# Two-layer graph attention on one core: normalised attention of layer 2 kept in PSUM, in the bank where rows are turned, with the low half of hT computed between the guard's steps

## Chip, cores and metric

One core of a Trainium2 chip. The metric is the device time of one execution in microseconds (us). The five engines are called PE (matmul; PEld is its weight load), DVE (VectorE), ACT (ScalarE), POOL (GpSimd) and SP (which only issues DMAs here).

## The reference

64 graphs of 128 nodes and 384 features pass through two attention layers with 12 heads of 32. Each layer normalises the rows, applies a ReLU, projects, attends inside the graph and adds the result to its input:

```
h = relu(layernorm(x));  x = x + L0(h, adj)
  L0: q,k,v = h@Wq+bq, h@Wk+bk, h@Wv+bv
      scores = q.k/sqrt(32) + beta*adj, masked where adj <= 0; out = softmax(scores) @ v
h = relu(layernorm(x));  x = x + L1(h, adj)
  L1: q,k,v = h@Wq.T, h@Wk.T, h@Wv.T + bv
      scores = q.k/sqrt(384) + 2*adj; rows of scores that are all zero give p = 0
      out = (softmax(scores) @ v) @ Wo.T + bo
```

## The kernel before

Every float32 factor is split into a high and a low float16 half, and a product is three matmuls (high*high, high*low, low*high). One loop over steps t runs as a software pipeline: 128 passes (graph k = 0 to 63 in the first layer, k = 64 to 127 the same graphs in the second), one entering in each step. All engines walk the same steps, each with its instructions in an order written out by hand in its `step(t)`, and semaphores alone tie them together. The constants LOAD ... STORE say by how many steps a stage runs ahead of or behind t. In a step of the second layer (t from 64 to 127):

- **PE**: `project_values(t)` into bank `ps_v`; `project(t, 0)` into `ps_qk`; `score(t-4)`; `project(t, 1)` again into `ps_v`, so it first waits until `values_low(t)` has read that bank (`s_vals`); `attend(t-7)` into `ps_o`; `project_out(t-9)` into `ps_qk`; `turn_rows(t+5)`, three transposes into `ps_turn` (L994 to L1003).
- **ACT**: `rows_high(t+4)` reads `ps_turn` and writes the high half of hT (L521); then `normal_rows`, `qk_high(t, 0)`, `values_high(t)`, `attn_high(t-8)` (L587), `qk_high(t, 1)` (L550, which waits for `project(t, 1)`), and the exponentials and high halves of graph t-5.
- **DVE**: `reciprocals(t-8)` (L751 to L758), `normalise(t-8)` (L772), `values_low(t)` (L684), `rows_low(t+4)` (L674: reads `ps_turn` and the high half from `rows_high`), `qk_low(t, 0)`, `attn_low(t-8)` (L779), `statistics`, `qk_low(t, 1)`, `aggregate`, then twelve heads of scores and row maxima (L723) with `finish(t-9)` between them.
- **POOL**: `add_out_bias(t-7)` (L446), `shift(t-5)` (L398), `low_last(t-6)` (L417), `scaled_tops(t-5)` (L405), `low_first(t-6)` (L411), `make_bias(t)` (L434), `values_low(t-1)` (L440), and in every fourth step four short instructions of the row normaliser (L382 to L391).
- **SP**: loads, stores, and the transposing DMAs `turn_attn(t-8)` and `turn_probs`.

The guard is the rule for rows of zero scores. `reciprocals` makes the reciprocals of the row sums (L751), an is-zero flag times the sum into a corner of `ps_o` (L754, `zero_top`), and clears the reciprocal where the flag says so (L758). `normalise` multiplies `ps_o` by the reciprocals into `attn`, two buffers in SBUF. `attn_high` rounds it to float16 into `attn16`, and `attn_low` subtracts that from `attn`, both operands in SBUF:

```
nc.vector.tensor_tensor(attn16[:, k % 2, 1, :], attn[:, k % 2, :], attn16[:, k % 2, 0, :], ALU.subtract)
```

All eight PSUM banks are taken: four for scores, and `ps_qk`, `ps_v`, `ps_o`, `ps_turn`.

Of the kernel before, what the change touches and what calls it, by code (L numbers as in the profile page):

```python
# [50 lines left out]
def two_layers(nc, x, adj, weights, q_bias, k_bias, v_bias, beta, v1_bias, o_bias, out):  # L51
# [5 lines left out]
    with ExitStack() as ctx:  # L57
# [34 lines left out]
        adj_in = sb("adj_in", [P, 2, BG, P])  # L92
        bias = sb("bias", [P, 2, BG, P])
        scores = sb("scores", [P, RING, HEADS, P])
        top = sb("top", [P, RING, HEADS])
        log_top = sb("log_top", [P, RING, HEADS - SHIFTED])
        probs = sb("probs", [P, 2, 2, HEADS, P], F16)
        probsT = sb("probsT", [P, 2, 2, HEADS, P], F16)
        recip = sb("recip", [P, HEADS])
        attn = sb("attn", [P, 2, D])  # L100
        attn16 = sb("attn16", [P, 2, 2, D], F16)
        attnT = sb("attnT", [P, 2, 2, KT, P], F16)
        y = sb("y", [P, RING, D])
# [5 lines left out]
        ps_o = bank("ps_o")  # L109
        ps_turn = bank("ps_turn")  # L110
        zero_top = ps_o[:, HEADS * VW + 4:HEADS * VW + 4 + HEADS]
        hidden = ps_s[:, 0:2, UNITS * P:(UNITS + 1) * P]

        s_w = [sem(f"s_w{n}") for n in range(RING)]
# [225 lines left out]
        def _(pool):  # L340
# [53 lines left out]
            def shift(k):  # L394

                pool.wait_ge(s_top_first, k + 1)
                t = scores[:, k % RING, 0:SHIFTED]
                nc.gpsimd.tensor_tensor(t, t, top[:, k % RING, 0:SHIFTED].unsqueeze(2).to_broadcast([P, SHIFTED, P]),  # L398
                                        ALU.subtract).then_inc(s_shift, 1)

            def scaled_tops(k):

                pool.wait_ge(s_top_last, k + 1)
                pool.nop(nofuse=True)
                nc.gpsimd.tensor_scalar(log_top[:, k % RING, :], top[:, k % RING, SHIFTED:HEADS], -1.0,  # L405
                                        math.log(PSCALE), ALU.mult, ALU.add).then_inc(s_log_top, 1)

            def low_first(k):
# [92 lines left out]
        def _(act):  # L501
# [79 lines left out]
            def attn_high(k):  # L581

                act.wait_ge(s_attn, k + 1 - GRAPHS)
                if layer_of(k - 2) == 1:

                    act.wait_ge(s_attnT[k % 2], DMA * ((k - GRAPHS) // 2))
                nc.scalar.activation(attn16[:, k % 2, 0, :], attn[:, k % 2, :], ACT.Copy).then_inc(s_attn_hi, 1)  # L587

            act.wait_ge(s_consts, 4)
            nc.scalar.activation(one_exp[:, :], log_scale[:, :], ACT.Exp).then_inc(s_one_exp, 1)  # L590
# [57 lines left out]
        def _(dve):  # L648
# [70 lines left out]
            def scores_and_tops(k, first, last, ready):  # L719

                for h in range(first, last):
                    u, j = divmod(h, UNIT)
                    ins = nc.vector.tensor_tensor_reduce(  # L723
                        scores[:, k % RING, h, :], ps_s[:, j, P * u:P * (u + 1)], bias[:, k // BG % 2, k % BG, :],
                        SCALES[layer_of(k)], LOWEST, ALU.add, ALU.max, top[:, k % RING, h:h + 1])
                if ready is not None:
                    ins.then_inc(ready, 1)

# [18 lines left out]
            def reciprocals(k):  # L747

                dve.wait_ge(s_o, k + 1)
                sums = heads(ps_o[:, 0:HEADS * VW])[:, :, HD]  # L750
                nc.vector.reciprocal(recip[:, :], sums).then_inc(s_recip, 1)  # L751
                if layer_of(k) == 1:

                    nc.vector.scalar_tensor_tensor(zero_top, top[:, k % RING, :], 0.0, sums,  # L754
                                                   ALU.is_equal, ALU.mult).then_inc(s_guard, 1)
                    dve.wait_ge(s_recip, k + 1)
                    dve.wait_ge(s_guard, k - GRAPHS + 1)
                    nc.vector.scalar_tensor_tensor(recip[:, :], zero_top, all_equal[:, 0:1], recip[:, :],  # L758
                                                   ALU.is_lt, ALU.mult).then_inc(s_keep, 1)

            def normalise(k):

                if layer_of(k) == 1:
                    dve.wait_ge(s_keep, k - GRAPHS + 1)
                    dst, ready = attn[:, k % 2, :], s_attn
                else:
                    dve.wait_ge(s_recip, k + 1)
                    if k >= RING:

                        dve.wait_ge(s_store[k % RING], DMA * (k // RING))  # L770
                    dst, ready = y[:, k % RING, :], s_y
                nc.vector.tensor_tensor(heads(dst), heads(ps_o[:, 0:HEADS * VW])[:, :, 0:HD],  # L772
                                        recip[:, :].unsqueeze(2).to_broadcast([P, HEADS, HD]), ALU.mult) \
                    .then_inc(ready, 1)

            def attn_low(k):

                dve.wait_ge(s_attn_hi, k - GRAPHS + 1)
                nc.vector.tensor_tensor(attn16[:, k % 2, 1, :], attn[:, k % 2, :], attn16[:, k % 2, 0, :],  # L779
                                        ALU.subtract).then_inc(s_attn_lo, 1)  # L780

            def finish(k):
# [45 lines left out]
            def step(t):  # L828
# [40 lines left out]
                else:  # L869
                    if late is not None:  # L870
                        reciprocals(t - LATE)
                        normalise(t - LATE)
                    if layer_of(t) == 1:
                        values_low(t)
                    if layer_of(t + SPLIT) is not None:
                        rows_low(t + SPLIT)
                    if layer_of(t) == 1:
                        qk_low(t, 0)
                    if late == 1:
# [18 lines left out]
        def _(pe):  # L898
# [95 lines left out]
            def turn_rows(k):  # L994
# [5 lines left out]
                elif k > 2 * BG:  # L1000

                    pe.wait_ge(s_hT_lo, k)
                turn(h_rows[:, k % 2, :], turned(k)).then_inc(s_hT, 1)  # L1003

            def project_out(k):
# [72 lines left out]
```

## Time and profile before

| what | value |
|---|---|
| median of 3 runs | 1011.7 us (1011.29 to 1012.65) |
| profiled execution, its own time | 1012.64 us |
| its span, first to last instruction | 1010.9 us |
| busy, share of the span | PE 94%, POOL 90%, DVE 87%, ACT 86% |
| mean granted TensorE clock over the span | 0.977 |
| DMA busy share, largest queue | 90.8% |
| chain that ended last, by engine | PE 50%, POOL 26%, issue 7%, DVE 6%, DMA 6% |

A timeline row has the start in us, the duration in us, the engine, the line of the program, the operation, and output and input tiles; a bracket at its end says how long the engine idled before and what released it. Instructions of one engine overlap at their ends: the next one usually starts before the duration of the one ahead is over, so the pace of an engine is the distance between starts. A row with x9 stands for nine instructions in a run. The first steps of the second layer lie at about 440 us, the last at about 940 us; what follows is the pipeline running empty.

### The profile page before, as it was taken

How to read it: one execution, taken by the hardware profiler on the slowest of the kernel's cores; microseconds unless marked ns; L12 is line 12 of the kernel's file. 1: busy time of each engine (PE TensorE's matmuls, PEld its weight loads, DVE VectorE, ACT ScalarE, POOL GpSimd, SP SyncE). 2: the span in 40 equal slices, each digit the busy share in tenths (PEclk: the TensorE clock that was granted, in tenths of full speed). 3: DMA queues.
4: the chain of work that ended last, by engine and by line, in shares of the span. 5: the costliest groups of instructions: out<-in, count | busy, mean ns of one | idle time of the engine just before them, and what ended most of it. 6: DMA issues, size and time to landing. Idle time of an engine off the chain costs nothing.

```text
span 1010.9 us, 38471 instructions
## 1 busy us (share of the span) xinstructions
PE 946.9 (94%) x13696; PEld 618.4 (61%) x13696; DVE 880.5 (87%) x4428; ACT 870.2 (86%) x1865; POOL 907.4 (90%) x920
## 2 busy tenths in 40 slices
PE   4899999999999999998899999999999999999765
PEld 2456666666666666665556666666666666666432
DVE  5589999999989899987789999999999999989763
ACT  4599999999999999988788888888888888888660
POOL 3679999999999999999999999999999999999981
PEclk9999999999999999999999999999999999999877
DMA  8158999999999999999799999999999998987974
GB/s 288 55 106 176 194 191 191 200 200 186 181 191 202 175 203 186 186 193 159 151 180 184 186 166 189 181 181 194 167 194 182 179 191 174 161 169 151 174 157 110
DMA packets 510594, 179.00 MB, mean 177 GB/s; under 512 B 458306, under 2 KB 510404, under 8 KB 510404
## 3 DMA queue, kind: packets, MB, share of 16 engines
q1 hardware_dynamic: 510404, 176.56, 90.8%
q8 instruction: 109, 1.79, 0.8%
q14 instruction: 81, 0.66, 0.2%
HBM read 38.08 MB, written 25.17 MB: 63 GB/s over the span
## 4 chain that ended last, share of the span: by engine, by line
PE 50%; POOL 26%; issue 7%; DVE 6%; DMA 6%; SPq 3%; ACT 2%; POOLq 0%; DVEq 0%; ACTq 0%
PE ps_qk L912 19%; PE ps_v L912 17%; PE ps_o L990 7%; POOL probs L417 6%; POOL probs L411 6%; DMA probsT<-probs 5%; PE ps_s L974 4%; POOL scores L398 3%; PE ps_turn L903 2%; POOL vals L440 2%; DVE scores L723 2%; POOL xin L446 2%; DVE attn L779 1%; POOL rstd L387 1%; POOL y L423 1%
## 5 line engine op out<-in xcount | busy, mean ns | idle before, releaser
L723 DVE CUSTOM_DVE_ANT_0 scores<-ps_s,bias 128x128 f32<-128x128 f32 x1536 | 342.0, 285 | 0.0
L912 PE MATMUL ps_qk<-hT,w 128*128 128x512 f16 x1152 | 269.9, 379 | 3.4 <-DVE y L788 2.8
L557 ACT ACTIVATE scores<-scores,log_top 128x128 f32<-128x128 f32 x768 | 237.5, 392 | 6.9 <-POOL log_top L405 6.2
L411 POOL TENSOR_TENSOR probs<-scores,probs 128x768 f16<-128x768 f32 x128 | 214.0, 1672 | 5.5
L417 POOL TENSOR_TENSOR probs<-scores,probs 128x768 f16<-128x768 f32 x128 | 211.1, 1649 | 6.6 <-ACT probs L572 1.9
L912 PE MATMUL ps_v<-w,hT 128*128 128x384 f16 x1152 | 212.0, 330 | 2.5 <-issue 2.5
L398 POOL TENSOR_TENSOR scores<-scores,top 128x768 f32<-128x768 f32 x128 | 188.3, 1471 | 4.7 <-DVE top L723 4.7
L912 PEld LDWEIGHTS ps_qk<-hT,w 128*128 128x128 f16 x1152 | 112.1, 98 | 129.2 <-issue 8.2
L990 PE MATMUL ps_o<-vals,probsT 128*128 128x33 f16 x4608 | 137.8, 178 | 20.0 <-DMA probsT<-probs 16.8
L912 PEld LDWEIGHTS ps_v<-w,hT 128*128 128x128 f16 x1152 | 113.2, 99 | 69.9 <-issue 6.3
L990 PEld LDWEIGHTS ps_o<-vals,probsT 128*128 128x128 f16 x4608 | 129.0, 96 | 34.1 <-DMA probsT<-probs 27.6
L912 PE MATMUL ps_v<-hT,w 128*128 128x256 f16 x1116 | 143.0, 273 | 4.5 <-DVE vals L684 3.5
L723 DVE DVE_READ_ACCUMULATOR2_ANT top<- 128x1 f32 x1536 | 126.7, 82 | 0.1
L912 PEld LDWEIGHTS ps_v<-hT,w 128*128 128x128 f16 x1116 | 102.2, 98 | 39.9 <-DVE vals L687 9.5
L564 ACT ACTIVATE scores<-scores,log_scale 128x768 f32<-128x768 f32 x128 | 118.9, 929 | 5.0 <-POOL scores L398 4.9
L912 PE MATMUL ps_qk<-w,attnT 128*128 128x384 f16 x576 | 113.6, 346 | 4.1 <-DMA attnT<-attn 3.3
L572 ACT ACTIVATE probs<-scores 128x768 f16<-128x768 f32 x128 | 107.4, 839 | 2.2
L578 ACT ACTIVATE probs<-scores 128x768 f16<-128x768 f32 x128 | 106.2, 830 | 0.0
L974 PEld LDWEIGHTS ps_s<-qk 32*128 32x128 f16 x4608 | 65.8, 93 | 50.5 <-issue 50.5
L515 ACT ACTIVATE h_rows<-xin,neg_mean,rstd 128x384 f32<-128x384 f32 x128 | 89.2, 700 | 7.7 <-POOL neg_mean L391 7.6
L974 PE MATMUL ps_s<-qk 32*128 32x128 f16 x4608 | 87.7, 216 | 8.4 <-DVE top L723 8.4
L912 PEld LDWEIGHTS ps_qk<-w,attnT 128*128 128x128 f16 x576 | 54.2, 102 | 39.2 <-issue 9.8
(74 smaller groups left out, 1398.2 us busy)
## 6 DMA issues: line engine op xcount, KB each, us to landing
xin<-in_x_dram SPq DMA_DIRECT2D x64, 192.0 KB, 3.2
x<-y SPq DMA_DIRECT2D x64, 192.0 KB, 3.8
xin<-x SPq DMA_DIRECT2D x64, 192.0 KB, 3.5
out_dram<-y SPq DMA_DIRECT2D x64, 192.0 KB, 3.5
adj_in<-in_adj_dram SPq DMA_DIRECT2D x32, 256.0 KB, 3.8
probsT<-probs SPq DMA_TRANSPOSE x256, 4.0
scores<-in_L_gnn_Wv_dram SPq DMA_DIRECT2D x2, 576.0 KB, 6.8
scores<-in_L_gnn_Wq_dram SPq DMA_DIRECT2D x2, 576.0 KB, 7.4
```

What stands on the lines that cost most here:

```text
L398: nc.gpsimd.tensor_tensor(t, t, top[:, k % RING, 0:SHIFTED].unsqueeze(2).to_broadcast([P, SHIFTED, P]), ALU.subtract).then_inc(s_shift, 1)
L411: nc.gpsimd.tensor_tensor(probs[:, k % 2, 1, 0:SHIFTED], scores[:, k % RING, 0:SHIFTED], probs[:, k % 2, 0, 0:SHIFTED], ALU.subtract).then ...
L417: nc.gpsimd.tensor_tensor(probs[:, k % 2, 1, SHIFTED:HEADS], scores[:, k % RING, SHIFTED:HEADS], probs[:, k % 2, 0, SHIFTED:HEADS], ALU.su ...
L515: nc.scalar.activation(h_rows[:, k % 2, :], rows_of(k), ACT.Identity, bias=neg_mean[:, b, r:r + 1], scale=rstd[:, b, r:r + 1]).then_inc(s_ ...
L557: ins = nc.scalar.activation(t, t, ACT.Exp, bias=log_top[:, k % RING, j:j + 1])
L564: nc.scalar.activation(t, t, ACT.Exp, bias=log_scale[:, 0:1]).then_inc(s_exp_first, 1)
L572: nc.scalar.activation(probs[:, k % 2, 0, SHIFTED:HEADS], scores[:, k % RING, SHIFTED:HEADS, :], ACT.Copy) \
L578: nc.scalar.activation(probs[:, k % 2, 0, 0:SHIFTED], scores[:, k % RING, 0:SHIFTED, :], ACT.Copy) \
L723: ins = nc.vector.tensor_tensor_reduce(scores[:, k % RING, h, :], ps_s[:, j, P * u:P * (u + 1)], bias[:, k // BG % 2, k % BG, :], SCALES[l ...
L912: ins = nc.tensor.matmul(dst, stationary(a, t), moving(b, t), start=(row is None and t == 0 and n == 0), stop=(t == KT - 1 and n == 2))
L974: ins = nc.tensor.matmul(ps_s[:, j, P * u:P * (u + 1)], qk16[rows, b, 0, a, u, tokens], qk16[rows, b, 1, c, u, tokens], start=(n == 0), st ...
L990: ins = nc.tensor.matmul(ps_o[:, VW * h:VW * (h + 1)], probsT[:, k % 2, a, h, :], vals[:, k // BG % 2, k % BG, b, h, :], start=(m == 0), s ...
```

## The change

`attn` is no longer a pair of SBUF buffers but the first 384 columns of the bank `ps_turn`. Since that bank holds the turned rows of graph t+4 until `rows_high` and `rows_low` have read them, `rows_low(t+4)` moves ahead of `normalise(t-8)`: it now stands behind L754 and ahead of the guard's last step, which becomes a function of its own (`guard`). `turn_rows(t+5)` on PE waits for `attn_low(t-8)` in addition, `normalise` for the `attn_low` before it. `top` gets eight buffers for four. The first layer's steps keep their order.

```diff
--- before.py
+++ after.py
@@ -92,12 +92,11 @@
         adj_in = sb("adj_in", [P, 2, BG, P])
         bias = sb("bias", [P, 2, BG, P])
         scores = sb("scores", [P, RING, HEADS, P])
-        top = sb("top", [P, RING, HEADS])
+        top = sb("top", [P, 2 * RING, HEADS])
         log_top = sb("log_top", [P, RING, HEADS - SHIFTED])
         probs = sb("probs", [P, 2, 2, HEADS, P], F16)
         probsT = sb("probsT", [P, 2, 2, HEADS, P], F16)
         recip = sb("recip", [P, HEADS])
-        attn = sb("attn", [P, 2, D])
         attn16 = sb("attn16", [P, 2, 2, D], F16)
         attnT = sb("attnT", [P, 2, 2, KT, P], F16)
         y = sb("y", [P, RING, D])
@@ -109,6 +108,7 @@
         ps_o = bank("ps_o")
         ps_turn = bank("ps_turn")
         zero_top = ps_o[:, HEADS * VW + 4:HEADS * VW + 4 + HEADS]
+        attn = ps_turn[:, 0:D]
         hidden = ps_s[:, 0:2, UNITS * P:(UNITS + 1) * P]
 
         s_w = [sem(f"s_w{n}") for n in range(RING)]
@@ -395,14 +395,14 @@
 
                 pool.wait_ge(s_top_first, k + 1)
                 t = scores[:, k % RING, 0:SHIFTED]
-                nc.gpsimd.tensor_tensor(t, t, top[:, k % RING, 0:SHIFTED].unsqueeze(2).to_broadcast([P, SHIFTED, P]),
+                nc.gpsimd.tensor_tensor(t, t, top[:, k % (2 * RING), 0:SHIFTED].unsqueeze(2).to_broadcast([P, SHIFTED, P]),
                                         ALU.subtract).then_inc(s_shift, 1)
 
             def scaled_tops(k):
 
                 pool.wait_ge(s_top_last, k + 1)
                 pool.nop(nofuse=True)
-                nc.gpsimd.tensor_scalar(log_top[:, k % RING, :], top[:, k % RING, SHIFTED:HEADS], -1.0,
+                nc.gpsimd.tensor_scalar(log_top[:, k % RING, :], top[:, k % (2 * RING), SHIFTED:HEADS], -1.0,
                                         math.log(PSCALE), ALU.mult, ALU.add).then_inc(s_log_top, 1)
 
             def low_first(k):
@@ -584,7 +584,7 @@
                 if layer_of(k - 2) == 1:
 
                     act.wait_ge(s_attnT[k % 2], DMA * ((k - GRAPHS) // 2))
-                nc.scalar.activation(attn16[:, k % 2, 0, :], attn[:, k % 2, :], ACT.Copy).then_inc(s_attn_hi, 1)
+                nc.scalar.activation(attn16[:, k % 2, 0, :], attn, ACT.Copy).then_inc(s_attn_hi, 1)
 
             act.wait_ge(s_consts, 4)
             nc.scalar.activation(one_exp[:, :], log_scale[:, :], ACT.Exp).then_inc(s_one_exp, 1)
@@ -722,7 +722,7 @@
                     u, j = divmod(h, UNIT)
                     ins = nc.vector.tensor_tensor_reduce(
                         scores[:, k % RING, h, :], ps_s[:, j, P * u:P * (u + 1)], bias[:, k // BG % 2, k % BG, :],
-                        SCALES[layer_of(k)], LOWEST, ALU.add, ALU.max, top[:, k % RING, h:h + 1])
+                        SCALES[layer_of(k)], LOWEST, ALU.add, ALU.max, top[:, k % (2 * RING), h:h + 1])
                 if ready is not None:
                     ins.then_inc(ready, 1)
 
@@ -751,32 +751,37 @@
                 nc.vector.reciprocal(recip[:, :], sums).then_inc(s_recip, 1)
                 if layer_of(k) == 1:
 
-                    nc.vector.scalar_tensor_tensor(zero_top, top[:, k % RING, :], 0.0, sums,
+                    nc.vector.scalar_tensor_tensor(zero_top, top[:, k % (2 * RING), :], 0.0, sums,
                                                    ALU.is_equal, ALU.mult).then_inc(s_guard, 1)
-                    dve.wait_ge(s_recip, k + 1)
-                    dve.wait_ge(s_guard, k - GRAPHS + 1)
-                    nc.vector.scalar_tensor_tensor(recip[:, :], zero_top, all_equal[:, 0:1], recip[:, :],
-                                                   ALU.is_lt, ALU.mult).then_inc(s_keep, 1)
+
+            def guard(k):
+
+                dve.wait_ge(s_recip, k + 1)
+                dve.wait_ge(s_guard, k - GRAPHS + 1)
+                nc.vector.scalar_tensor_tensor(recip[:, :], zero_top, all_equal[:, 0:1], recip[:, :],
+                                               ALU.is_lt, ALU.mult).then_inc(s_keep, 1)
 
             def normalise(k):
 
+                sums, r = heads(ps_o[:, 0:HEADS * VW])[:, :, 0:HD], recip[:, :].unsqueeze(2).to_broadcast([P, HEADS, HD])
                 if layer_of(k) == 1:
+
                     dve.wait_ge(s_keep, k - GRAPHS + 1)
-                    dst, ready = attn[:, k % 2, :], s_attn
+                    if layer_of(k - 1) == 1:
+
+                        dve.wait_ge(s_attn_lo, k - GRAPHS)
+                    nc.vector.tensor_tensor(heads(attn), sums, r, ALU.mult).then_inc(s_attn, 1)
                 else:
                     dve.wait_ge(s_recip, k + 1)
                     if k >= RING:
 
                         dve.wait_ge(s_store[k % RING], DMA * (k // RING))
-                    dst, ready = y[:, k % RING, :], s_y
-                nc.vector.tensor_tensor(heads(dst), heads(ps_o[:, 0:HEADS * VW])[:, :, 0:HD],
-                                        recip[:, :].unsqueeze(2).to_broadcast([P, HEADS, HD]), ALU.mult) \
-                    .then_inc(ready, 1)
+                    nc.vector.tensor_tensor(heads(y[:, k % RING, :]), sums, r, ALU.mult).then_inc(s_y, 1)
 
             def attn_low(k):
 
                 dve.wait_ge(s_attn_hi, k - GRAPHS + 1)
-                nc.vector.tensor_tensor(attn16[:, k % 2, 1, :], attn[:, k % 2, :], attn16[:, k % 2, 0, :],
+                nc.vector.tensor_tensor(attn16[:, k % 2, 1, :], attn, attn16[:, k % 2, 0, :],
                                         ALU.subtract).then_inc(s_attn_lo, 1)
 
             def finish(k):
@@ -869,11 +874,14 @@
                 else:
                     if late is not None:
                         reciprocals(t - LATE)
+                    if layer_of(t + SPLIT) is not None:
+                        rows_low(t + SPLIT)
+                    if late == 1:
+                        guard(t - LATE)
+                    if late is not None:
                         normalise(t - LATE)
                     if layer_of(t) == 1:
                         values_low(t)
-                    if layer_of(t + SPLIT) is not None:
-                        rows_low(t + SPLIT)
                     if layer_of(t) == 1:
                         qk_low(t, 0)
                     if late == 1:
@@ -1000,6 +1008,9 @@
                 elif k > 2 * BG:
 
                     pe.wait_ge(s_hT_lo, k)
+                if layer_of(k - TURN - LATE) == 1:
+
+                    pe.wait_ge(s_attn_lo, k - TURN - LATE + 1 - GRAPHS)
                 turn(h_rows[:, k % 2, :], turned(k)).then_inc(s_hT, 1)
 
             def project_out(k):
```

**DVE, one step of the second layer.** The rows are instructions in program order with the semaphores that each waits on; `hT` of L674 is the low half of the turned rows, `vals` of L684 frees `ps_v`. Before:

```order
L751 RECIPROCAL recip<-ps_o 128x12 [waits s_o]
L754 SCALAR_TENSOR_TENSOR ps_o<-top,ps_o 128x12
L758 SCALAR_TENSOR_TENSOR recip<-ps_o,all_equal,recip 128x12 [waits s_guard,s_recip]
L772 TENSOR_TENSOR attn<-ps_o,recip 128x384 [waits s_keep]
L684 TENSOR_TENSOR vals<-ps_v,v_row 128x384 [waits s_v_lo,s_v]
L674 SCALAR_TENSOR_TENSOR hT<-ps_turn,hT 128x3x128 [waits s_hT_hi]
L701 TENSOR_TENSOR qk<-ps_qk,qk 128x512 [waits s_qk_hi]
L779 TENSOR_TENSOR attn<-attn 128x384 [waits s_attn_hi]
```

And of the change:

```order
L751 RECIPROCAL recip<-ps_o 128x12 [waits s_o]
L754 SCALAR_TENSOR_TENSOR ps_o<-top,ps_o 128x12
L674 SCALAR_TENSOR_TENSOR hT<-ps_turn,hT 128x3x128 [waits s_hT_hi]
L761 SCALAR_TENSOR_TENSOR recip<-ps_o,all_equal,recip 128x12 [waits s_guard,s_recip]
L773 TENSOR_TENSOR ps_turn<-ps_o,recip 128x384 [waits s_attn_lo,s_keep]
L684 TENSOR_TENSOR vals<-ps_v,v_row 128x384 [waits s_v_lo,s_v]
L701 TENSOR_TENSOR qk<-ps_qk,qk 128x512 [waits s_qk_hi]
L784 TENSOR_TENSOR attn<-ps_turn,attn 128x384 [waits s_attn_hi]
```

L674 with its wait for ACT's high half has moved from behind `vals` to three places ahead of it; the last row now reads PSUM.

**PE, from project(t, 1) to turn_rows of the same step,** of the change (before, the rows are the same with lines 8 lower, and the first transpose waits for two semaphores):

```order
L920 MATMUL ps_v<-hT,w 128x256 [waits s_vals]
L920 MATMUL ps_v<-hT,w 128x256 x8
L998 MATMUL ps_o<-vals,probsT 128x33 [waits s_attn,s_v_lo,s_probsT1]
L998 MATMUL ps_o<-vals,probsT 128x33 x35
L920 MATMUL ps_qk<-w,attnT 128x384 [waits s_qk_lo,s_attnT1]
L920 MATMUL ps_qk<-w,attnT 128x384 x8
L911 MATMUL ps_turn<-ident,h_rows 128x128 [waits s_attn_lo,s_hT_lo,s_h]
L911 MATMUL ps_turn<-ident,h_rows 128x128 x2
```

No instruction of PE has moved; the transposes have the one new wait, `s_attn_lo`.

## Rows read from the trace of the kernel before

**Rows 1.** Windows, 600 to 700 us: busy us of PE, PEld, DVE, ACT, POOL; PEclk; DMA.

```profile
600.00:700.00 100.00, 98.58 (x1386) 64.16 (x1387) 94.40 (x452) 86.96 (x187) 95.47 (x100) 1.00 1.00 183
```

**Rows 2.** Groups by line, 600 to 900 us: the low half of attn (busy, mean).

```profile
L779 DVE TENSOR_TENSOR attn<-attn 128x384 f16<-128x384 f32 x37 | 37.7, 1020 | 3.0
```

**Rows 3.** Timeline, 698 to 731 us: POOL and L779 (start, duration, engine, line).

```profile
698.39 1.65 POOL L417 TENSOR_TENSOR probs<-scores,probs 128x768 f16<-128x768 f32 x1
...
700.12 0.46 POOL L405 TENSOR_SCALAR log_top<-top 128x6 f32<-128x6 f32 x1
...
707.77 0.56 DVE L779 TENSOR_TENSOR attn<-attn 128x384 f16<-128x384 f32 x1
...
707.91 1.93 POOL L411 TENSOR_TENSOR probs<-scores,probs 128x768 f16<-128x768 f32 x1
...
715.15 0.20 POOL L405 TENSOR_SCALAR log_top<-top 128x6 f32<-128x6 f32 x1
715.43 1.65 POOL L411 TENSOR_TENSOR probs<-scores,probs 128x768 f16<-128x768 f32 x1
715.57 1.92 DVE L779 TENSOR_TENSOR attn<-attn 128x384 f16<-128x384 f32 x1
...
724.61 0.39 POOL L405 TENSOR_SCALAR log_top<-top 128x6 f32<-128x6 f32 x1
...
730.31 1.66 POOL L417 TENSOR_TENSOR probs<-scores,probs 128x768 f16<-128x768 f32 x1
```

**Rows 4.** Timeline, one regular step of layer 2: DVE, PE and ACT around values_low.

```profile
705.57 0.55 DVE L684 TENSOR_TENSOR vals<-ps_v,v_row 128x384 f32<-128x384 f32 x1
...
706.82 1.16 PE L912 MATMUL ps_v<-hT,w 128*128 128x256 f16 x9
...
710.19 0.49 PE L903 MATMUL ps_turn<-ident,h_rows 128*128 128x128 f32 x3
...
712.37 0.16 DVE L754 SCALAR_TENSOR_TENSOR ps_o<-top,ps_o 128x12 f32<-128x12 f32 x1
712.49 0.47 ACT L521 ACTIVATE hT<-ps_turn 128x384 f16<-128x384 f32 x1
712.64 0.23 DVE L758 SCALAR_TENSOR_TENSOR recip<-ps_o,all_equal,recip 128x12 f32<-128x12 f32 x1
...
712.90 0.56 DVE L772 TENSOR_TENSOR attn<-ps_o,recip 128x384 f32<-128x384 f32 x1
713.38 0.55 DVE L684 TENSOR_TENSOR vals<-ps_v,v_row 128x384 f32<-128x384 f32 x1
...
713.84 0.55 DVE L674 SCALAR_TENSOR_TENSOR hT<-ps_turn,hT 128x384 f16<-128x384 f32 x1
```

**Rows 5.** Timeline, two places where the waiter stood ready: rows_low, and PE.

```profile
449.98 0.47 ACT L521 ACTIVATE hT<-ps_turn 128x384 f16<-128x384 f32 x1
450.48 0.56 DVE L674 SCALAR_TENSOR_TENSOR hT<-ps_turn,hT 128x384 f16<-128x384 f32 x1 [0.34 <-ACT hT L521]
...
722.50 0.55 DVE L684 TENSOR_TENSOR vals<-ps_v,v_row 128x384 f32<-128x384 f32 x1
...
723.09 0.88 PEld L912 LDWEIGHTS ps_v<-hT,w 128*128 128x128 f16 x9 [0.24 <-DVE vals L684]
```

**Rows 6.** Timeline, values_low of graphs 64, 72, 80 and 120, one per step.

```profile
442.71 0.55 DVE L684 TENSOR_TENSOR vals<-ps_v,v_row 128x384 f32<-128x384 f32 x1
...
504.41 0.56 DVE L684 TENSOR_TENSOR vals<-ps_v,v_row 128x384 f32<-128x384 f32 x1 [1.76 <-POOL vals L440]
...
570.30 0.55 DVE L684 TENSOR_TENSOR vals<-ps_v,v_row 128x384 f32<-128x384 f32 x1
...
890.13 0.55 DVE L684 TENSOR_TENSOR vals<-ps_v,v_row 128x384 f32<-128x384 f32 x1
```

**Rows 7.** Chain that ended last, its two longest L779 pieces in the tail.

```profile
945.71 0.94 DVE attn L779
...
989.40 1.09 DVE attn L779
```

## Prediction

> **What bounds the kernel now.** I read the windows view first, to see which engines are full in the second layer. Between 600 and 700 us PE is busy for 98.58 of 100 us at a granted clock of 1.00 (the upper level, 2.4 GHz), POOL for 95.47, DVE for 94.40 [rows 1]; a reader should see that two engines have next to nothing left, so the pace must be read from distances between starts, not from shares. The first layer's steps keep their instructions, so the change is decided in the second layer alone.
>
> The groups by line come next, for one oddity: `attn_low` takes 1.02 us on average [rows 2], for 384 elements. The timeline says why [rows 3]. Alone it takes 0.56 us (at 707.77). At 715.57 it starts 0.14 us behind POOL's L411, which ends at 717.08, and takes 1.92 us, 1.36 more: it waits that POOL instruction out. It also works the other way: L411 behind the `attn_low` of 707.77 takes 1.93 where 1.65 is usual, and L405 takes 0.46 and 0.39 where 0.20 is usual. `attn_low` is the one tensor-tensor instruction of DVE in this layer with both operands in SBUF.
>
> Then the pace. L417 of POOL starts at 698.39 and, four steps on, at 730.31 [rows 3]: 31.92, or 7.98 a step, with POOL's instructions back to back. A regular step of the rest is shorter: `values_low` starts at 705.57 and 713.38 [rows 4], 7.81, with PE running from one product into the next. So POOL sets the mean, and every fourth step or so is longer. Over graphs 80 to 120 the mean is (890.13 - 570.30) / 40 = 8.00, over graphs 72 to 80 it is 65.89 / 8 = 8.24, over 64 to 72 it is 61.70 / 8 = 7.71 [rows 6].
>
> **The change part by part.** *The collisions go.* With `attn` in PSUM, `attn_low` has one SBUF operand, as `values_low` has, which runs beside POOL in 0.55 us [rows 4]. POOL's four steps lose 0.26 + 0.28 + 0.19 = 0.73 us by the three stretched instructions of [rows 3], so POOL needs at most 31.19 / 4 = 7.80 a step, and PE 7.81. If nothing else stood in the way, the step would be 7.81.
>
> *The move of `rows_low` builds a ring.* Now `values_low(t)` comes behind `rows_low(t+4)`, the guard and `normalise`, and `project(t, 1)` on PE waits for `values_low(t)`. `rows_low` waits for `rows_high`, which ACT reaches only at the end of the chain that starts with the product of the previous step's `project`. From PE's start of that product to the start of `rows_high` it is 712.49 - 706.82 = 5.67 us [rows 4]. Round the ring [rows 4, 5]:
>
> - PE's product to `rows_high`: 5.67
> - start of `rows_high` to start of a `rows_low` that stands ready: 450.48 - 449.98 = 0.50
> - `rows_low` to the guard: 0.46, the distance at which the equally large L684 lets its successor start (713.84 - 713.38)
> - guard to `normalise`: 712.90 - 712.64 = 0.26
> - `normalise` to `values_low`: 713.38 - 712.90 = 0.48
> - `values_low` itself: 0.55
> - its end to PE's next weights: 723.09 - 723.05 = 0.04, say 0.05
>
> Together 7.97 us. That is more than PE's 7.81 and POOL's 7.80, so I take it as the new step: PE will stand about 0.16 us a step ahead of `project(t, 1)`, waiting for DVE. Before, the same ring is slack: `values_low` was ready at 706.12, and PE came at 706.82 [rows 4]. What is late next is thus `values_low`, and behind it on DVE stand `qk_low` and `attn_low`, on ACT `values_high` and `attn_high`; they have that 0.16 too.
>
> *Unknown sizes, each from both sides.* `normalise` now writes PSUM, which no row of layer 2 shows for 384 elements. The nearest is `zero_top`, which writes PSUM in 0.16 where the guard writes SBUF in 0.23 [rows 4]: between 0.07 less and, taking the same difference the other way, 0.07 more; I take 0, since what counts is when the next may start. The guard waits for two semaphores. Today it starts 0.11 behind the end of L754 where `normalise` starts 0.03 behind the guard [rows 4]; the 0.08 between them may come back in the ring at the guard and at `normalise`, which now waits for two as well. I take 0, since by then both of the second semaphores are long given. So the ring is 7.90 at best and 8.13 to 8.20 at worst.
>
> *New wait on PE.* The transposes start at 710.19 [rows 4], the `attn_low` of that step ends at 708.33 [rows 3]: 1.86 of cover. If it went, `project_values(t+1)`, queued behind, would be late by the rest. I cost it at nothing, as the larger ring of `top`, which no wait touches.
>
> *The sum.* Graphs 80 to 120: 40 x (7.97 - 8.00) = -1.0 (by 319.83 against 318.8). Graphs 72 to 80: 8 x 7.97 = 63.8 against 65.89, -2.1. Graphs 64 to 72 have no guard yet, so the ring there is 7.71, 61.7 in all, what it is today; but POOL is late there once in four steps, after its normaliser (the row of 504.41 waited 1.76 for POOL [rows 6]), and such a delay now meets a ring without slack. Between 0 and 1.8, I take +0.8. In the tail two `attn_low` of 0.94 and 1.09 lie on the chain itself [rows 7]; at 0.55 they save 0.39 and 0.54, together -0.9. Sum -3.2. The profiled execution took 1012.64, so 1009.4 for it. It lies 0.94 above the median, and I put the difference on the median: **1008.5 us**, 0.3% faster.
>
> The page "VectorE: DVE Perf Modes" of the Trainium skill, section on the TRN2 errata, speaks against the change: it gives VectorE a fixed part of 120 cycles from PSUM and 58 from SBUF at 0.96 GHz, an estimated 0.065 us more for `attn_low`, by which the two of the tail would save 0.13 less and the sum would be -3.1. The rows don't show the difference (0.56 at 707.77 from SBUF [rows 3], 0.55 for L684 from PSUM [rows 4]), and I follow them.
>
> **The rivals.** *PE sets the pace.* If a part of the ring shrinks, or `rows_high` comes earlier than it does behind a full PE, the 48 steps of graphs 72 to 120 take 48 x 7.81 = 374.9 against 385.72: -10.8, with the tail -11.7, so 1000.0 us. For it: both full engines could do it. Against: the ring is made of seven distances that rows show, and 0.16 would have to go. 8%.
>
> The page "SBUF — State Buffer" of the Trainium skill, section on its two separate sides, states that a VectorE instruction with two SBUF inputs and a GpSimd instruction exclude each other, whoever starts first keeping the port for its whole length. The row at 715.57 agrees, and by that rule alone this rival would be the result.
>
> *The ring is longer than today's step (slower).* One mechanism: the second semaphore, an instruction of its own, costs its 0.08 at the guard and again at `normalise`. Then the ring is 8.13, 48 x 8.13 = 390.2 against 385.72, +4.5; with +0.8 and -0.9 it is 1016.1 us. It is slower by over 0.2% as soon as the ring exceeds about 8.08. For it: the 0.08 is there today. Against: today's guard waits for the instruction directly ahead of it; in the change 0.46 us lie between. 17%.
>
> *It doesn't do what it says.* If `attn_low` still excludes POOL with its one SBUF operand, POOL stays at 7.98 beside a ring of 7.97; only the +0.8 is left, 1012.5 us. Against: `values_low` and the scores, with one SBUF operand, never stretch. 5%.
>
> **How the numbers follow.** The forecast has 70%: a ring between 7.90 and 8.03, which is 48 x 0.07 = 3.3 below and 48 x 0.06 = 2.9 above, so 1005.2 to 1011.4 for it alone. What a measurement of this kernel can tell from no change is 0.2%, 2.0 us: faster means under 1009.7. Of the forecast's 70, 52 lie there and 18 within 0.2%. Faster is 52 + 8 = 60%, the same 18 + 4 = 22%, slower 17 + 1 = 18%. The range leaves out the first rival (8%) and the upper part of the second (some 10%): 1004 to 1014.5 us.
>
> **What would show it.** Right: `attn_low` near 0.55 in every step and L405 always 0.20; POOL with gaps of some 0.2 us a step; `rows_low` waiting for `rows_high` by more than 0.5 us in each step of layer 2; PE's weights of `project(t, 1)` waiting for L684 in nearly all steps; an even step of 7.97 in place of three short ones and a long one. Wrong: an even 7.81 (no ring), a step over 8.03, or waits at the transposes for `attn_low`. The prediction as a whole would be wrong if the step changed where I have no term, in the first layer or in the transposing DMAs.

## The result and the profile after

The changed kernel takes 1008.8 us (median of 20 runs, 1006.27 to 1012.24) against 1012.68 for the kernel before (20 runs beside it, 1010.44 to 1017.88). The ratio is 0.9958, 95% interval 0.9944 to 0.9971: faster by 0.4%. The profiled execution has a span of 1007.5 us where that of before has 1010.9.

The second layer is cut here at the starts of `rows_high` (L521 of ACT) in steps 64, 72, 80 and 120, which the change moves on no engine. Cut at `values_low`, as in [rows 6], the stretches would partly show that `values_low` itself now stands later in its step. In the timeline (start and length in us, engine, line, instruction) of the kernel before:

```profile
441.25 0.47 ACT L521 ACTIVATE hT<-ps_turn 128x384 f16<-128x384 f32 x1
503.79 0.47 ACT L521 ACTIVATE hT<-ps_turn 128x384 f16<-128x384 f32 x1
568.79 0.47 ACT L521 ACTIVATE hT<-ps_turn 128x384 f16<-128x384 f32 x1
888.77 0.47 ACT L521 ACTIVATE hT<-ps_turn 128x384 f16<-128x384 f32 x1
```

and of the changed kernel:

```profile
441.86 0.47 ACT L521 ACTIVATE hT<-ps_turn 128x384 f16<-128x384 f32 x1
504.37 0.47 ACT L521 ACTIVATE hT<-ps_turn 128x384 f16<-128x384 f32 x1
568.85 0.47 ACT L521 ACTIVATE hT<-ps_turn 128x384 f16<-128x384 f32 x1
887.97 0.47 ACT L521 ACTIVATE hT<-ps_turn 128x384 f16<-128x384 f32 x1
```

| stretch | before | after | difference | predicted |
|---|---|---|---|---|
| start to step 64 | 441.25 | 441.86 | +0.61 | 0 |
| 64 to 72 | 62.54 | 62.51 | -0.03 | +0.8 |
| 72 to 80 | 65.00 | 64.48 | -0.52 | -2.1 |
| 80 to 120 | 319.98 | 319.12 | -0.86 | -1.0 |
| 120 to the span's end | 122.1 | 119.5 | -2.6 | -0.9 |
| sum | 1010.9 | 1007.5 | -3.4 | -3.2 |

The sum is near, its division is not. The first line is no work of the change: layer 1 keeps its instructions, and over the eleven traces of this study step 64 comes anywhere between 439.1 and 445.9 us. Of the 4.0 us that the second layer gains, 2.6 lie behind step 120.

The regular step of the changed kernel, in the timeline of DVE, ACT and PE (in brackets the idle time ahead and what ended it):

```profile
704.36 0.16 DVE L754 SCALAR_TENSOR_TENSOR ps_o<-top,ps_o 128x12 f32<-128x12 f32 x1
704.48 0.47 ACT L521 ACTIVATE hT<-ps_turn 128x384 f16<-128x384 f32 x1
704.99 0.56 DVE L674 SCALAR_TENSOR_TENSOR hT<-ps_turn,hT 128x384 f16<-128x384 f32 x1 [0.47 <-ACT hT L521]
705.46 0.22 DVE L761 SCALAR_TENSOR_TENSOR recip<-ps_o,all_equal,recip 128x12 f32<-128x12 f32 x1
705.72 0.57 DVE L773 TENSOR_TENSOR ps_turn<-ps_o,recip 128x384 f32<-128x384 f32 x1
706.19 0.55 DVE L684 TENSOR_TENSOR vals<-ps_v,v_row 128x384 f32<-128x384 f32 x1
706.79 0.88 PEld L920 LDWEIGHTS ps_v<-hT,w 128*128 128x128 f16 x9 [0.28 <-DVE vals L684]
707.71 0.56 DVE L784 TENSOR_TENSOR attn<-ps_turn,attn 128x384 f16<-128x384 f32 x1 [0.27 <-ACT attn L587]
710.16 0.49 PE L911 MATMUL ps_turn<-ident,h_rows 128*128 128x128 f32 x3
712.46 0.47 ACT L521 ACTIVATE hT<-ps_turn 128x384 f16<-128x384 f32 x1
714.17 0.55 DVE L684 TENSOR_TENSOR vals<-ps_v,v_row 128x384 f32<-128x384 f32 x1
```

The ring can be read off it. `rows_high` to `rows_low` 704.99 - 704.48 = 0.51, to the guard 0.47, to `normalise` 0.26, to `values_low` 0.47, its 0.55, 0.05 to PE's weights at 706.79, and 712.46 - 706.79 = 5.67 to the next `rows_high`: 7.98. From one `values_low` to the next it is 714.17 - 706.19 = 7.98, and the steps from 80 to 120 are that: 319.12 / 40. Before, [rows 3, 4] had short steps of 7.81 and a long one.

The waits view of 600 to 900 us (engine, instruction, what it waits for: us in all, count, mean) has the ring at each of its joints:

```profile
PEld ps_v L920 <- DVE vals L684: 10.5, 38, 0.3
DVE hT L674 <- ACT hT L521: 17.0, 38, 0.5
POOL scores L398 <- DVE top L723: 4.3, 9, 0.6
POOL neg_mean L382 <- DVE mean_var L669: 4.3, 9, 0.7
```

PE's weights wait for `values_low` in all 38 steps, `rows_low` for `rows_high` in all 38 (17.0 / 38 = 0.45 each). POOL has 4.3 + 4.3 = 8.6 us of waits, 0.23 a step: it is no longer the bound. In the groups by line of the same stretch (total us, mean ns | idle before) nothing stretches any more:

```profile
L411 POOL TENSOR_TENSOR probs<-scores,probs 128x768 f16<-128x768 f32 x38 | 62.6, 1647 | 3.0
L773 DVE TENSOR_TENSOR ps_turn<-ps_o,recip 128x384 f32<-128x384 f32 x38 | 21.5, 566 | 1.3
L784 DVE TENSOR_TENSOR attn<-ps_turn,attn 128x384 f16<-128x384 f32 x38 | 21.2, 557 | 10.3 <-ACT attn L587 10.3
L405 POOL TENSOR_SCALAR log_top<-top 128x6 f32<-128x6 f32 x38 | 7.6, 199 | 3.2
```

`attn_low` takes 557 ns where it took 1020 [rows 2], L405 always 0.20.

### The profile page after: what moved, and what is told of

The parts are those of the page before. It is cut to its first block, busy times and chain, and to the rows that moved or that the text cites. A ratio compares the mean times of both kernels' runs of the same rounds, so it can differ in the third digit from the quotient of the medians.

```text
span 1007.5 us, 38534 instructions
## 1 busy us (share of the span) xinstructions
PE 943.3 (94%) x13696; PEld 620.2 (62%) x13696; DVE 856.2 (85%) x4428; ACT 871.3 (86%) x1865; POOL 893.4 (89%) x920
## 4 chain that ended last, share of the span: by engine, by line
PE 38%; ACT 22%; POOL 14%; issue 13%; DVE 6%; DMA 6%; SPq 1%; DVEq 0%; POOLq 0%; ACTq 0%
PE ps_v L920 17%; PE ps_qk L920 11%; ACT scores L557 9%; DMA probsT<-probs 5%; PE ps_o L998 5%; ACT scores L564 5%; ACT probs L578 4%; POOL probs L411 4%; POOL probs L417 4%; POOL scores L398 3%; DVE vals L684 3%; PE ps_s L982 3%; ACT hT L521 2%; PE ps_turn L911 2%; POOL y L423 1%
## 5 line engine op out<-in xcount | busy, mean ns | idle before, releaser
L411 POOL TENSOR_TENSOR probs<-scores,probs 128x768 f16<-128x768 f32 x128 | 211.1, 1650 | 5.5
L674 DVE SCALAR_TENSOR_TENSOR hT<-ps_turn,hT 128x384 f16<-128x384 f32 x120 | 63.3, 527 | 33.5 <-ACT hT L521 33.5
```

The costliest lines, as they stand in the source:

```text
L411: nc.gpsimd.tensor_tensor(probs[:, k % 2, 1, 0:SHIFTED], scores[:, k % RING, 0:SHIFTED], probs[:, k % 2, 0, 0:SHIFTED], ALU.subtract).then ...
```

## The experiments

**The theory.** Two effects of opposite sign: the bank ends the collisions of `attn_low` with POOL, and the moved order closes a ring of 7.97 us that takes the place of POOL as the bound. **Rivals.** A: the gain of the bank is all that counts and the order costs nothing, POOL or PE being the pace. B: the order is the gain (the pause between L754 and the guard is filled) and the bank gives nothing. Each is tried with one part alone, and the ring by making it shorter and longer.

**The bank without the ring.** `values_low` goes between `rows_low` and the guard:

```diff
                     if layer_of(t + SPLIT) is not None:
                         rows_low(t + SPLIT)
+                    if layer_of(t) == 1:
+                        values_low(t)
                     if late == 1:
                         guard(t - LATE)
                     if late is not None:
                         normalise(t - LATE)
-                    if layer_of(t) == 1:
-                        values_low(t)
```

> The change with values_low(t) put between rows_low and the guard, nothing else. Theory (ring): guard and normalise, 0.26 + 0.48 us, leave the ring from PE's product over ACT and DVE back to PE, so the ring falls from 7.98 to about 7.24, under what PE needs; the step becomes PE's 7.80 and the time falls by 0.17 us in some 50 steps, to about 1000 us where the change has 1008.8 (ratio to the kernel before about 0.988). Rival A (PSUM as the target of normalise, or reading it back, slows the step): step stays 7.98, time as the change. Rival B (POOL's own pace is the 7.98): the same, no gain.

Measured: 1002.47 us, ratio to before 0.9897 (0.986 to 0.9934). Its timeline:

```profile
706.31 0.56 DVE L674 SCALAR_TENSOR_TENSOR hT<-ps_turn,hT 128x384 f16<-128x384 f32 x1 [0.46 <-ACT hT L521]
706.79 0.55 DVE L684 TENSOR_TENSOR vals<-ps_v,v_row 128x384 f32<-128x384 f32 x1
707.25 0.22 DVE L761 SCALAR_TENSOR_TENSOR recip<-ps_o,all_equal,recip 128x12 f32<-128x12 f32 x1
707.95 0.88 PEld L920 LDWEIGHTS ps_v<-hT,w 128*128 128x128 f16 x9
714.60 0.55 DVE L684 TENSOR_TENSOR vals<-ps_v,v_row 128x384 f32<-128x384 f32 x1
```

The step is 714.60 - 706.79 = 7.81, the weights carry no wait, and in the windows view PE has no idle time (window, then busy us of PE, PEld, DVE, ACT, POOL with counts, granted clock, and so on):

```profile
700.00:800.00 100.00, 100.00 (x1419) 67.03 (x1408) 92.19 (x466) 88.70 (x195) 95.03 (x102) 1.00 1.04 189
```

So the ring, and nothing else, held the changed kernel above PE's 7.81. The ring through `values_low` is here 5.67 + 0.50 + 0.48 + 0.55 + 0.05 = 7.25, with 0.56 to spare.

**The order without the bank.** `attn` back in SBUF, the two new waits for `attn_low` gone with it, the order of the change kept:

```diff
+        attn = sb("attn", [P, 2, D])
...
-        attn = ps_turn[:, 0:D]
...
-                    if layer_of(k - 1) == 1:
-                        dve.wait_ge(s_attn_lo, k - GRAPHS)
-                    nc.vector.tensor_tensor(heads(attn), sums, r, ALU.mult).then_inc(s_attn, 1)
+                    nc.vector.tensor_tensor(heads(attn[:, k % 2, :]), sums, r, ALU.mult).then_inc(s_attn, 1)
...
-                if layer_of(k - TURN - LATE) == 1:
-                    pe.wait_ge(s_attn_lo, k - TURN - LATE + 1 - GRAPHS)
```

> The move of rows_low alone: order of the change, attn in its two SBUF buffers as before. Theory: the ring of 7.98 is there and the collisions of attn_low with POOL too; in one step of four attn_low waits some 1.4 us more, of which the ring's slack on DVE hides about 0.6, so the mean step is near 8.16 and the time about 1018 to 1021 us, slower than the kernel before by 0.6 to 0.8%. Rival (the filled pause between the guard's steps is the gain, the bank is incidental): as the change, 1007 to 1009 us.

Measured: 1018.41 us, ratio 1.0057 (1.0029 to 1.0085). Rival B falls: the order alone costs. One collision in its timeline, and the long step that follows it:

```profile
701.40 0.55 DVE L684 TENSOR_TENSOR vals<-ps_v,v_row 128x384 f32<-128x384 f32 x1
702.64 1.65 POOL L411 TENSOR_TENSOR probs<-scores,probs 128x768 f16<-128x768 f32 x1
702.95 1.75 DVE L781 TENSOR_TENSOR attn<-attn 128x384 f16<-128x384 f32 x1 [0.31 <-ACT attn L587]
709.93 0.55 DVE L684 TENSOR_TENSOR vals<-ps_v,v_row 128x384 f32<-128x384 f32 x1
717.90 0.55 DVE L684 TENSOR_TENSOR vals<-ps_v,v_row 128x384 f32<-128x384 f32 x1
```

`attn_low` starts 0.31 behind L411 and takes 1.75 in place of 0.56. The step around it is 709.93 - 701.40 = 8.53, the next 7.97: of the collision's 1.19 us, 0.56 reach the step. Of the 40 steps from 80 to 120, 30 have the ring's 7.96 to 7.98 and ten take 8.52 to 8.81.

**Neither ring nor bank.** `attn` in SBUF as above, and `values_low` in its place of the first experiment:

> attn in SBUF, rows_low moved, values_low between rows_low and the guard: no ring of 7.98, but the collisions. Theory: POOL's stretched instructions set the pace again, 8.0 a step over four steps with one long one, 1010 to 1015 us, as the kernel before; with the other three kernels it says that the collisions alone cost 10 us and the ring alone 6. Rival (the order by itself is what made the values-first kernel fast): 1002 us.

Measured: 1010.43 us, ratio 0.9986 (0.9964 to 1.0007), no difference that can be told. With it the four corners, as ratios to before:

| | `attn` in SBUF | `attn` in PSUM |
|---|---|---|
| `values_low` ahead of the guard | 0.9986 | 0.9897 |
| `values_low` behind `normalise` (ring) | 1.0057 | 0.9958 |

The bank is worth 0.9% in the first row and 1.0% in the second; the ring costs 0.6 to 0.7% in either column. Rival A falls by the rows, B by the columns. In the groups of this kernel (600 to 900 us) the collisions are all there:

```profile
L411 POOL TENSOR_TENSOR probs<-scores,probs 128x768 f16<-128x768 f32 x38 | 64.1, 1686 | 3.0
L781 DVE TENSOR_TENSOR attn<-attn 128x384 f16<-128x384 f32 x38 | 40.3, 1061 | 3.8
L405 POOL TENSOR_SCALAR log_top<-top 128x6 f32<-128x6 f32 x38 | 11.3, 298 | 3.2
```

**A longer ring.** One instruction, the `statistics` that stood behind `attn_low`, now stands between `normalise` and `values_low`; DVE has the same work as in the change:

```diff
+                    if layer_of(t) == 1 and layer_of(t + STAT) is not None:
+                        statistics(t + STAT)
                     if layer_of(t) == 1:
                         values_low(t)
...
-                    if layer_of(t + STAT) is not None:
-                        statistics(t + STAT)
```

> The change with statistics(t+9), 0.47 us, moved from behind attn_low to just ahead of values_low in steps 64 to 118; DVE's work is the same. Theory (ring): the ring is longer by 0.47, the even step 8.45 in place of 7.98, and 55 steps add up to 26 us: about 1034 us. Rival (DVE only has to do its work in time; it idles 0.75 us a step in the change): the idle time takes it up, no change, 1008 us.

Measured: 1034.49 us, ratio 1.022 (1.0173 to 1.0268). Its timeline gives the step:

```profile
709.75 0.56 DVE L674 SCALAR_TENSOR_TENSOR hT<-ps_turn,hT 128x384 f16<-128x384 f32 x1 [0.47 <-ACT hT L521]
710.96 0.55 DVE L661 BATCH_NORM_STATS2 stats<-xin 128x6 f32<-128x384 f32 x1
711.43 0.54 DVE L684 TENSOR_TENSOR vals<-ps_v,v_row 128x384 f32<-128x384 f32 x1
719.86 0.54 DVE L684 TENSOR_TENSOR vals<-ps_v,v_row 128x384 f32<-128x384 f32 x1
```

719.86 - 711.43 = 8.43 where the ring of 7.98 and the 711.43 - 710.96 = 0.47 of the added instruction make 8.45. What is put into the ring is paid nearly in full, though DVE has no more to do; its idle time does not take it up.

**The larger ring of `top`.** Back to RING buffers of it in the order of the change:

```diff
-        top = sb("top", [P, 2 * RING, HEADS])
+        top = sb("top", [P, RING, HEADS])
...
```

> The change with top back at four buffers for eight. Theory: no wait goes by that ring, even step 7.98, time as the change. Rival (the larger ring lets scores run ahead): a longer step, above 8.0.

One run: 1010.29 us, steps of 7.98 as in the change. No effect is seen.

**`values_low` ahead of `rows_low`,** directly behind L754, and in the first eight steps of layer 2 the order of the kernel before:

```diff
+                    if late == 0:
+                        normalise(t - LATE)
+                    if layer_of(t) == 1:
+                        values_low(t)
                     if layer_of(t + SPLIT) is not None:
                         rows_low(t + SPLIT)
                     if late == 1:
                         guard(t - LATE)
-                    if late is not None:
                         normalise(t - LATE)
-                    if layer_of(t) == 1:
-                        values_low(t)
```

> values_low(t) directly behind the flag (L754), then rows_low, guard and normalise; in steps 64 to 71, where layer-1 graphs are normalised, the order of the kernel before. Theory (ring): values_low no longer waits for rows_high at all, step 7.80 as with values_low between rows_low and the guard (1002.5 us there), and the first eight steps lose the 1.7 us that the change added: 999 to 1002 us, ratio to the kernel before 0.987 to 0.990. Rival (values_low so early waits for PE's own product, and DVE behind it): steps above 7.85, 1005 us.

Measured: 1002.05 us, ratio 0.9889 (0.9854 to 0.9924), regular steps of 7.80: the same as the first experiment. The 1.7 us that the first eight steps were to give back did not show: from `rows_high` in step 64 to that in step 72 it takes 62.49, as the kernel before and the change do. Either order beats both kernels of the case; once PE is the bound, it does not matter how far ahead of its need `values_low` stands.

**The first eight steps.** The order of the change, but that of before while `late == 0`, to see whether the moved order costs the +0.8 there:

```diff
+                    if late == 0:
+                        normalise(t - LATE)
+                        values_low(t)
                     if layer_of(t + SPLIT) is not None:
                         rows_low(t + SPLIT)
                     if late == 1:
                         guard(t - LATE)
-                    if late is not None:
                         normalise(t - LATE)
-                    if layer_of(t) == 1:
+                    if late == 1 and layer_of(t) == 1:
                         values_low(t)
```

> The change with the order of the kernel before in steps 64 to 71 only. Theory: values_low of graph 64 starts at 442.7 and not at 443.5, the stretch of graphs 64 to 72 is 61.7 and not 62.5 us, the step behind it stays 7.98. Rival (the added 1.7 us there comes from POOL's share of the work): as in the change.

One run: 1010.45 us. By the starts of `values_low` graphs 64 to 72 take 62.73 us, not 61.7: the expectation missed, and the time is the rival's. Its timeline, cut at `rows_high`, shows why:

```profile
441.73 0.47 ACT L521 ACTIVATE hT<-ps_turn 128x384 f16<-128x384 f32 x1
504.15 0.47 ACT L521 ACTIVATE hT<-ps_turn 128x384 f16<-128x384 f32 x1
570.17 0.47 ACT L521 ACTIVATE hT<-ps_turn 128x384 f16<-128x384 f32 x1
```

504.15 - 441.73 = 62.42, against 62.54 before and 62.51 in the change. All three are the same: the stretch costs nothing under either order, and the +0.84 that the starts of `values_low` show for the change (506.08 - 443.54 = 62.54 against 61.70 by [rows 6]) is that instruction's later place within step 72. The term of +0.8 had no cost to stand for. From 72 to 80 this kernel takes 66.02, 1.5 more than the change, all of it in the three steps behind the passage from the one order to the other (8.18, 8.38 and 9.58). Why they are longer was not tried, and it is one trace.

**The last eight graphs.** First the change with `attn` of graphs 120 to 127 in SBUF; then, the other way, the kernel before with these eight alone in the bank (and the wait for `attn_low` from graph 121 on):

```diff
+        def attn_of(k):
+            return attn[:, k % 2, :] if k < PASSES - 8 else ps_turn[:, 0:D]
...
-                nc.scalar.activation(attn16[:, k % 2, 0, :], attn[:, k % 2, :], ACT.Copy).then_inc(s_attn_hi, 1)
+                nc.scalar.activation(attn16[:, k % 2, 0, :], attn_of(k), ACT.Copy).then_inc(s_attn_hi, 1)
...
-                    dst, ready = attn[:, k % 2, :], s_attn
+                    if k > PASSES - 8:
+                        dve.wait_ge(s_attn_lo, k - GRAPHS)
+                    dst, ready = attn_of(k), s_attn
...
```

> The change with attn of the last eight graphs (120 to 127) in SBUF. Theory (tail): POOL comes into the last steps as far ahead as in the change, so of the 2.8 us that the tail behind values_low of graph 127 became shorter (67.1 to 64.3) only what attn_low and its neighbours lose to each other comes back: some 1.5 to 2 us, 65.8 to 66.3. Rival A (POOL's lead is all of it): 64.3. Rival B (collisions of these graphs are all of it): 67.1.

> The kernel before with attn of graphs 120 to 127 alone in ps_turn (no rows are turned any more when they are normalised, so no instruction moves and no ring arises). Theory (tail): the steps up to graph 120 are as before, 8.0 a step with POOL late; behind values_low of graph 127 the tail takes 65 to 66 us where the kernel before has 67.1 and the change 64.3: the bank in these graphs is worth more than half of the 2.8, POOL's lead the rest; the time falls by 1 to 2 us, ratio 0.998 to 0.999. Rival A (POOL's lead is all of it): 67.1. Rival B (the bank in these graphs is all of it): 64.3.

Measured for the first, one run: 1011.93 us. From `rows_high` in step 120 (888.30) to the span's end at 1010.2 it takes 121.9, against 119.5 in the change and 122.1 before. By the starts of `values_low` graph 127 to the end takes 66.67, 0.4 above the expected 65.8 to 66.3 and 0.4 under rival B's 67.1. TensorE's granted clock was at its lower level (1.2 GHz) from 985 us on in that trace, 0.50, where before has 0.65 between 985 and 995 us and 0.73 behind it; so this one says less than the other.

Measured for the second: 1013.23 us, ratio 0.9982 (0.996 to 1.0004), unclear as a time, since some 2.7 us of 1013 is little more than this interval. By its trace the same stretch takes 1010.2 - 890.84 = 119.4, what it takes in the change; by the starts of `values_low`, in which the expectations are put, graph 127 to the end takes 64.47 for an expected 65 to 66, nearer to the rival's 64.3. In this trace the eight graphs in the bank give the whole of the change's gain in the tail, without its order and without its lead on POOL.

The clock is a rival here too: its mean behind that `values_low` is 0.75 in this trace and 0.71 before. It can't be all, for the first experiment and the kernel with neither ring nor bank differ in the bank and its two waits alone, both have 0.72 there, and take 64.85 and 66.80. And from step 120 on the seven kernels with these eight graphs in the bank take 118.4 to 120.0 us, the four with them in SBUF 121.0 to 124.6.

Two rows of the tail of the first of these kernels (timeline of DVE, `attn_low`), and two of the second:

```profile
951.68 1.94 DVE L788 TENSOR_TENSOR attn<-attn_sb,attn 128x384 f16<-128x384 f32 x1 [0.59 <-ACT attn L591]
959.23 1.53 DVE L788 TENSOR_TENSOR attn<-attn_sb,attn 128x384 f16<-128x384 f32 x1 [0.59 <-ACT attn L591]
```

```profile
954.04 0.56 DVE L784 TENSOR_TENSOR attn<-ps_turn,attn 128x384 f16<-128x384 f32 x1 [0.56 <-ACT attn L590]
1001.58 0.56 DVE L784 TENSOR_TENSOR attn<-ps_turn,attn 128x384 f16<-128x384 f32 x1 [0.56 <-ACT attn L590]
```

## Why the prediction held, and where it did not

- *The collisions go.* Right: `attn_low` 557 ns in all 38 steps, L411 1647 ns for 1697 before, L405 199 for 308. The rule of the Trainium skill, "SBUF — State Buffer", section on its two separate sides, agrees with these rows: with one operand in PSUM the instruction leaves the pair that exclude each other. With both in SBUF the exclusion stays under either order (1024 ns with the ring, 1061 without).
- *The ring of 7.97.* Right in size and in its parts (7.98; the largest error of a part is 0.01), and shown as the bound from both sides: shorter it leaves the step at PE's 7.81, longer by 0.47 it makes it 8.43. The second semaphore's 0.08, on which the slower rival rested, does not come back: guard to `normalise` stays 0.26. That PE itself would set the pace (8%) is what the first experiment does, not the change.
- *Unknown costs.* `normalise` into PSUM takes 566 ns where into SBUF it took 557, and lets its successor start after 0.47, taken as 0.48. The transposes' new wait is covered: they start at 710.16, `attn_low` ends at 708.27. The larger `top` costs nothing.
- *VectorE from PSUM.* The Trainium skill, "VectorE: DVE Perf Modes", section on the TRN2 errata, made `attn_low` dearer by an estimated 0.065 us. The rows show 557 ns from PSUM and 558 alone from SBUF in the tail of before; the measurement decides, no dearer.
- *A sign that was put too sharply.* `rows_low` was to wait for `rows_high` by more than 0.5 us; it waits 0.45. The 0.50 of the ring is from start to start, and the wait ends with the activation's 0.47.
- *Graphs 64 to 72.* Wrong: +0.8 predicted for delays that meet a ring without slack, none measured; that the starts of `values_low` give +0.84 is an effect of the cut. The ring is there, 7.71 for seven steps on end, as the prediction had it, but the delays are not. In the waits view of 436 to 575 us the kernel before has

```profile
DVE vals L684 <- POOL vals L440: 6.5, 5, 1.8
```

and the change has no such line: `values_low` never waits for POOL there. In the kernel before the five waits fall in five steps on end (graphs 68 to 72), not once in four steps. Its steps 65 to 70 take 6.39 to 8.23, on average less than the ring, and step 71 takes 10.24; the even steps of the change add up to the same.
- *Graphs 72 to 80.* Mis-sized: -2.1 predicted, -0.52 measured. Of the 1.6 between them 0.89 is the cut: the 65.89 of [rows 6] begins at a `values_low` that waited for POOL, and `rows_high` gives 65.00. The rest, 64.48 - 63.76 = 0.72, is that two of these eight steps are longer than the ring (8.09 and 8.53, the others 7.98). What lengthens these two was not tried; the change with four buffers of `top` takes 63.87 there, so some of it differs from trace to trace.
- *The tail,* the term that was mis-sized: -0.9 predicted, -2.6 measured. The prediction counted the two longest `attn_low` on the merged chain [rows 7], 0.94 and 1.09; the tail of that chain has a third that is stretched:

```profile
975.30 0.77 DVE attn L779
```

The groups of the kernel before, from 940 us on, show what else was left out:

```profile
L446 POOL TENSOR_TENSOR xin<-xin,o_row 128x384 f32<-128x384 f32 x8 | 9.3, 1157 | 0.0
L779 DVE TENSOR_TENSOR attn<-attn 128x384 f16<-128x384 f32 x9 | 6.7, 744 | 4.8 <-ACT attn L587 4.7
```

All nine `attn_low` mean 744 where they now take 558, 9 x 0.186 = 1.7 us, and the eight L446 of POOL 1157 where they now take 1002, 1.2 us. Of these 2.9 us 2.6 show in the time; that little is hidden because engines wait for each other by turns there is argued, not shown. That the bank in the last graphs is the cause is shown by the kernel before with it there (119.4 from step 120 on) and by the two kernels that differ in the bank alone; graph 119, whose 0.94 the prediction counted, stays in SBUF in the first of these three. How the 2.6 divide between DVE's, POOL's and the clock's share was not tried.
- *The sum is partly luck.* Graphs 64 to 80 gained 0.8 us less than was forecast (-0.5 for -1.3), the tail 1.7 more, and step 64 came 0.6 later. And the 1008.5 starts from a median of three runs, 1011.7, which 20 runs put at 1012.7: the difference is -3.9 for a predicted -3.2.

## What to carry to other kernels

When an instruction is moved ahead of one that frees a bank, ask what the moved one waits for: if its input comes, by whatever way round, from the product that the freed bank admits, a ring has closed, and its length, summed from start to start, is the new step if it exceeds the busiest engine's. So put the instruction that admits the next product early, here ahead of the guard and `normalise`, worth 0.6%. And sum a collision's cost in a tail over all instructions that collide there, on both engines, not over those that one chain happens to name; here that sum, 2.9 us, came nearer to the measured 2.6 than the chain's 0.9.

## What the runs showed of the hardware

- `attn_low` on DVE pays nothing for having one of its two operands in PSUM (557 ns against 558), and ACT gains by it: `attn_high` of 384 elements takes 472 ns from PSUM in the change where it took 512 from SBUF.
- What a collision costs `attn_low` is the rest of POOL's instruction, less 0.13 to 0.16 us, in all 186 that five traces hold: it took up to 2.05 us for its 0.56. With one operand in PSUM none of the 448 in eight traces took more than 0.56, though 296 of them started with over 0.2 us of a POOL instruction still to run. POOL's small L405 took half as much again on average (308 for 199 ns).
- The same instructions in layer 1 brought step 64 to its start at 439.1 to 445.9 us in eleven traces. A difference of a few us in one trace against another is therefore read stretch by stretch, not off the span, and cut at an instruction that the change does not move.
